# Low part of the chain's weight blocks on VectorE: two subtractions of 512 columns instead of one of 1024

## The chip, the cores and the metric

The kernel runs on one Trainium2 chip, on all 8 of its NeuronCores, each with its own share of the batch and no exchange between them. The metric is the time on the device in microseconds (us) from start to end of the slowest core.

## The reference, cut to what matters

The reference sends 64 sequences of 64 tokens of width 256 through four cross-attention layers against one context tensor: two narrow layers of 16 heads of 16 (L0, L1, the second with an MLP), an attention over channels (L2), and a layer (L3) with two wide cross attentions of 16 heads of 128 and an MLP.

```python
# a wide attention, used twice (n = 1, 2), then the MLP
h = _layer_norm(x, ln_scale, ln_offset)
qh = (h @ wq + bq); kh = (ctx @ wk + bk); vh = (ctx @ wv + bv)      # 16 heads of 128
kh, vh = [kh, bias_k], [vh, bias_v]                                  # one learned key and value more
weights = softmax(qh @ kh.T / sqrt(128))
x = x + (weights @ vh) @ wo + bo
x = x + gelu(_layer_norm(x, ...) @ w_fc1 + b_fc1) @ w_fc2 + b_fc2
```

Everything is float32. The kernel keeps that accuracy on TensorE by splitting each operand into a high part (a copy rounded to the type float32r) and a low part (the operand minus its high part), and by adding three products: high by high, low by high, high by low.

## The kernel before, in words

Each core holds 8 sequences (512 tokens). Most weights come through one "chain" of 28 blocks of 128 x 1024 floats (list CHAIN): blocks 0 to 3 for the narrow layers, 4 to 7 for the first MLP, 8 to 15 for the first wide attention (wide0), 16 to 23 for the second (wide1), 24 to 27 for the last MLP. A block passes three stations:

- SyncE (SP) loads it into chain_raw, which has 2 slots, once the low part of the block two before is done (load_chain).
- ScalarE (ACT) writes the high part, chain_hi, of 4 slots (chain_high_part, L1013).
- VectorE (DVE) writes the low part, chain_lo = chain_raw - chain_hi, in one TENSOR_TENSOR of 1024 columns with both inputs in SBUF (chain_low_part, L1327), and counts the semaphore chain_low up. TensorE (PE) waits for that semaphore before it uses the block.

The key and value weights of the wide attentions come as 16 further blocks ("kv"). Their low part is made by GpSimd (POOL): kv_lo (L1762), a subtraction of 1024 columns, right behind it kv_shift (L1768), one of 256 columns, and then a small copy of the learned key (L1776). POOL also does the subtraction of the row maximum in the narrow attentions (probs, L1783), the normalising of the wide softmax (probs_wide, L1805), the bias rows (x<-x,rows, L1751) and a small power (rstd, L1741).

Each engine has its own program, written out by hand. Where in it a block is split is set by one table for all engines (place_splits with the kinds "chain" and "kv"): in the narrow layers by slot, in an MLP by step, in the wide attentions by one of 27 steps, three for each pair of heads. DVE's part of a wide attention (wide under block.vector) does for each pair of heads: row_max and exp_wide of the first head (L1602, L1605; the latter frees the bank of scores, for which PE waits with the next scores, L857), row_sum and inv_sum (L1612, L1614; POOL's probs_wide waits for this), the same for the second head, head_lo of the pair before (L1621), and then the fills and splits of the three steps. So a chain_lo stands in DVE's row behind inv_sum and ahead of the next row_max or of a read of a finished value (L1341). PE turns probs_wide (L870), and attends with it (L884).

A chain split and a kv split fall in the same step at four places: blocks 11, 12 and 15 at steps 0, 3 and 15 of wide0, and block 18 at step 0 of wide1, with block 19 at step 1 right behind it.

Of the kernel before, what the change touches and what calls it, by code (L numbers as in the profile page):

```python
# [19 lines left out]
ALU = mybir.AluOpType  # L20
ACT = mybir.ActivationFunctionType
AX = mybir.AxisListType
F32 = mybir.dt.float32
# [40 lines left out]

BLOCK = 1024
CHAIN_RAW, CHAIN_SLOTS = 2, 4
KV_SLOTS = 2
KV_BLOCK = BLOCK + 2 * 2 * WHD
KV_ALONE = 6
# [100 lines left out]
def wait_count(engine, semaphore, value):  # L170

    if value > 0:
        engine.wait_ge(semaphore, value)
# [26 lines left out]
def cross_attention_stack(nc, a, out):  # L200
    with ExitStack() as ctx:
        def sbuf(name, shape, dtype=F32):
            return ctx.enter_context(nc.sbuf_tensor(name, shape, dtype))

        def sem(name):
            return ctx.enter_context(nc.semaphore(name))
# [9 lines left out]
        chain_raw, kv_raw = sbuf("chain_raw", [P, CHAIN_RAW, BLOCK]), sbuf("kv_raw", [P, KV_BLOCK])  # L216
        chain_hi, chain_lo = (sbuf(f"chain_{part}", [P, CHAIN_SLOTS, BLOCK], F32R) for part in ("hi", "lo"))
        kv_hi, kv_lo = (sbuf(f"kv_{part}", [P, KV_SLOTS, BLOCK], F32R) for part in ("hi", "lo"))
        kv_shift = sbuf("kv_shift", [P, KV_SLOTS, 2 * WHD])
        columns, rows = sbuf("columns", [P, COLUMN_COUNT]), sbuf("rows", [P, len(ROWS), D])  # L220
# [57 lines left out]
        def raw_slot(u):  # L278

            return 0 if u < KV_ALONE else u % 2  # L280

        def raw_of(u):
            return contexts[:].rearrange("p a t d -> p (a t d)")[:, 0:KV_BLOCK] if raw_slot(u) else kv_raw[:, :]

        def raw_loads(u):
            return sum(raw_slot(e) == raw_slot(u) for e in range(u + 1))

        def col(name, i=0):
            return columns[:, COLUMNS[name][0] + i:COLUMNS[name][0] + i + 1]
# [27 lines left out]
        def wide_head(i, h):  # L317
# [3 lines left out]
            if i == 0 or spare_at < 0:  # L321
                return head_hi[:, h % 2, :], head_lo[:, h % 2, :]
            if spare_at >= 2 * KV_SLOTS:
                return cT_hi[:, spare_at - 2 * KV_SLOTS, :], cT_lo[:, spare_at - 2 * KV_SLOTS, :]
            part = slice(spare_at % 2 * TOK, (spare_at % 2 + 1) * TOK)
# [8 lines left out]
        chain_high, chain_low, kv_high, kv_low, kv_shifted, learned_key = (sem(s) for s in (  # L334
            "chain_high", "chain_low", "kv_high", "kv_low", "kv_shifted", "learned_key"))
# [131 lines left out]
        def _(pe):  # L467
# [47 lines left out]
            def key_or_value(piece):  # L515
# [11 lines left out]
                if bank is turn_bank and u >= KV_UNITS // 2:  # L527
                    pe.wait_ge(w_turned_read, HEAD_PAIRS)
                hi, lo = kv_hi[:, u % KV_SLOTS, :], kv_lo[:, u % KV_SLOTS, :]
                k_hi, k_lo = (w[:, 0:TOK].rearrange("p (k n) -> p k n", k=KT) for w in (hi, lo))  # L530
# [473 lines left out]
        def _(act):  # L1004
# [11 lines left out]
            def kv_high_part(u):  # L1016
                act.wait_ge(kv_loaded[raw_slot(u)], 16 * raw_loads(u))
                wait_count(act, kv_full, PIECES * (u - KV_SLOTS + 1))
                nc.scalar.activation(kv_hi[:, u % KV_SLOTS, :], raw_of(u)[:, 0:BLOCK], ACT.Identity).then_inc(kv_high, 1)  # L1019
# [298 lines left out]
        def _(dve):  # L1318
            def split(*place):
                for kind, b in SPLIT.get(place, []):  # L1320
                    if kind == "chain":
                        chain_low_part(b)

            def chain_low_part(b):
                dve.wait_ge(chain_high, b + 1)
                at = b % CHAIN_SLOTS
                nc.vector.tensor_tensor(chain_lo[:, at, :], chain_raw[:, b % CHAIN_RAW, :], chain_hi[:, at, :].bitcast(F32),  # L1327
                                        ALU.subtract).then_inc(chain_low, 1)

            def fill(*place, pieces=slice(None)):  # L1330
                for piece in FILL.get(place, [])[pieces]:
# [326 lines left out]
            for s in range(2):  # L1658
                scale_rows("ctx", s, c, c_norm)
            chain_low_part(0)  # L1660
            turned_low("ctx0", 0, c0T_hi, c0T_lo)
            dve.wait_ge(columns_loaded, 16)
# [8 lines left out]
            for m in range(KT):  # L1671
                last = nc.vector.tensor_scalar(bk_block[:, m, :], columns[:, COLUMNS["in_block"][0]:COLUMNS["in_block"][0] + QH],
                                               col("bk1", m), None, ALU.mult)
            last.then_inc(bk_ready, 1)
            chain_low_part(1)
            given_low_part("x0", 1, xT_hi, xT_lo)
            dve.wait_ge(zeroed, 2)
# [285 lines left out]
```

## Time and profile before

| | us |
|---|---|
| runs of the kernel, in the order taken | 445.14, 430.67, 442.10 |
| median of the three | 442.1 |
| the profiled execution, its own time | 431.25 |
| span of its slowest core (core 7), first to last instruction | 429.3 |
| spans of its 8 cores | 424.5 to 429.3 |
| mean granted TensorE clock of the cores, as a share of full speed | 0.966 to 0.984 |

The difference between 431.25 and 429.3 is time ahead of the first and behind the last instruction. All rows below are of core 7 unless they say otherwise. In a timeline a row reads: start, duration, engine, line, operation, what is written <- what is read, shape, count, and in brackets how long the engine stood idle before it and what ended that. A recorded duration runs from the time an instruction starts on its engine to its end, so it includes time in which it is held up by something else. The next instruction on the same engine can start a little before the recorded end.

### The profile page before, as it was taken

The numbers are of one execution on the slowest core, as the hardware profiler recorded it, in microseconds if no ns is written. First come the engines' busy times: TensorE is split into PE (matmuls) and PEld (weight loads), VectorE is DVE, ScalarE is ACT, GpSimd is POOL, SyncE is SP. The second block draws the span as 40 slices with busy tenths as digits, with TensorE's granted clock in tenths as the row PEclk, the third lists the DMA queues.
The fourth block names the chain that finished last, engine by engine and source line by source line (L and its number), as shares of the span: only waits on it lengthen the run. The fifth ranks groups of instructions, "written<-read, shape, count | busy, mean of one in ns | idle before, by whom it ended". The sixth has DMA issues, their size and how long they took to land.

```text
span 429.3 us, 9762 instructions; the slowest of 8 cores (424.5 to 429.3 us)
## 1 busy us (share of the span) xinstructions
PE 396.5 (92%) x3938; PEld 346.5 (81%) x3938; DVE 256.3 (60%) x533; ACT 234.2 (55%) x442; POOL 129.3 (30%) x135
## 2 busy tenths in 40 slices
PE   6798999998999999888999999998879999998797
PEld 5687887887998766667988988897669898887797
DVE  6568678584757647647644456547375354764743
ACT  3578735836676455456364364535455544664562
POOL 3375232731130302225432251434152410120300
PEclk9589999999999999999999999998889999999699
DMA  7747240130114200603321304212131011111001
GB/s 153 240 122 183 78 140 8 42 108 2 52 57 156 82 2 0 191 6 124 124 64 63 124 2 142 106 56 96 48 100 50 2 50 50 53 51 50 0 2 50
DMA packets 9996, 32.51 MB, mean 76 GB/s; under 512 B 1312, under 2 KB 3168, under 8 KB 9952
## 3 DMA queue, kind: packets, MB, share of 16 engines
q1 hardware_dynamic: 9952, 31.88, 24.2%
q8 instruction: 32, 0.52, 0.5%
q14 instruction: 12, 0.10, 0.1%
HBM read 30.31 MB, written 0.52 MB: 72 GB/s over the span
## 4 chain that ended last, share of the span: by engine, by line
PE 75%; DVE 11%; ACT 5%; issue 4%; DMA 2%; POOL 2%; SPq 0%; ACTq 0%; DVEq 0%; POOLq 0%
PE bank L488 38%; PE bank L904 9%; PE bank L737 5%; PE bank L857 4%; PE bank L634 3%; PE bank L884 3%; PE bank L604 3%; DVE x_norm L1370 2%; DMA mask_bytes<-in_mask 2%; PE bank L792 2%; DVE chain_lo L1327 2%; PE bank L472 2%; PE bank L870 1%; PE bank L614 1%; PE bank L811 1%
## 5 line engine op out<-in xcount | busy, mean ns | idle before, releaser
L1327 DVE TENSOR_TENSOR chain_lo<-chain_raw,chain_hi 128x1024 fp32r<-128x1024 f32 x28 | 43.8, 1568 | 16.8 <-ACT chain_hi L1013 16.8
L1805 POOL TENSOR_TENSOR probs_wide<-exp_wide,inv_sum 128x256 f32<-128x256 f32 x32 | 20.6, 645 | 108.1 <-DVE inv_sum L1614 108.1
L488 PE MATMUL bank<-xT_hi,chain_hi 128*128 128x256 f32 (+1 forms) x148 | 41.8, 366 | 4.0 <-issue 1.8
L488 PE MATMUL bank<-xT_lo,chain_hi 128*128 128x256 f32 (+1 forms) x148 | 38.7, 345 | 0.4 <-DVE xT_lo L1384 0.2
L488 PE MATMUL bank<-xT_hi,chain_lo 128*128 128x256 f32 (+1 forms) x148 | 38.4, 343 | 0.0
L1219 ACT ACTIVATE q_wide<-bank,columns 128x512 f32<-128x512 f32 x32 | 22.0, 688 | 26.4 <-PE bank L488 25.1
L1602 DVE TENSOR_REDUCE row_max<-bank 128x4 f32<-128x260 f32 x32 | 13.3, 414 | 38.1 <-PE bank L857 38.1
L1762 POOL TENSOR_TENSOR kv_lo<-kv_raw,kv_hi 128x1024 fp32r<-128x1024 f32 x11 | 26.3, 2388 | 29.1 <-ACT kv_hi L1019 29.0
L1741 POOL TENSOR_TENSOR rstd<-rstd,minus_half 128x2 f32<-128x2 f32 x14 | 10.2, 728 | 78.9 <-DVE rstd L1363 78.9
L1013 ACT ACTIVATE chain_hi<-chain_raw 128x1024 fp32r<-128x1024 f32 x28 | 29.4, 1049 | 7.0 <-DMA chain_raw<-in_chain 6.5
L1225 ACT ACTIVATE exp_wide<-exp_wide 128x260 f32<-128x260 f32 x32 | 13.5, 421 | 35.4 <-DVE exp_wide L1605 35.1
L488 PEld LDWEIGHTS bank<-xT_hi,chain_hi 128*128 128x128 f32 x148 | 25.0, 204 | 7.8 <-issue 6.5
L488 PE MATMUL bank<-kv_hi,cT_hi 128*128 128x256 f32 x128 | 27.4, 296 | 2.5 <-DVE late_store L1341 0.9
L488 PEld LDWEIGHTS bank<-xT_lo,chain_hi 128*128 128x128 f32 x148 | 26.7, 204 | 3.7 <-DVE xT_lo L1377 0.5
L488 PEld LDWEIGHTS bank<-xT_hi,chain_lo 128*128 128x128 f32 x148 | 26.8, 204 | 2.6
L1783 POOL TENSOR_TENSOR probs<-probs,row_max 128x512 f32<-128x512 f32 x16 | 17.8, 1115 | 30.7 <-DVE row_max L1436 30.7
L488 PE MATMUL bank<-kv_hi,cT_lo 128*128 128x256 f32 x128 | 25.9, 284 | 0.0
L488 PE MATMUL bank<-kv_lo,cT_hi 128*128 128x256 f32 x128 | 25.9, 284 | 0.0
L1621 DVE SCALAR_TENSOR_TENSOR head_lo<-bank,columns,head_hi 128x256 fp32r<-128x256 f32 x52 | 21.6, 477 | 6.2 <-ACT head_hi L1241 5.6
L488 PEld LDWEIGHTS bank<-kv_hi,cT_hi 128*128 128x128 f32 x128 | 20.4, 192 | 5.3 <-DVE late_store L1341 1.5
L488 PE MATMUL bank<-cT_hi,kv_hi 128*128 128x512 f32 x64 | 22.2, 429 | 0.0
L1518 DVE TENSOR_TENSOR hidden_lo<-hidden,hidden_hi 128x512 fp32r<-128x512 f32 x16 | 11.8, 739 | 16.1 <-ACT hidden_hi L1169 16.1
(198 smaller groups left out, 1053.2 us busy)
## 6 DMA issues: line engine op xcount, KB each, us to landing
chain_raw<-in_chain SPq DMA_DIRECT2D x28, 512.0 KB, 4.1
kv_raw<-in_kv SPq DMA_DIRECT2D x11, 768.0 KB, 5.4
contexts<-in_kv SPq DMA_DIRECT2D x5, 768.0 KB, 5.5
v_there<-v_here SPq DMA_DIRECT2D x8, 128.0 KB, 4.3
rows<-in_rows SPq DMA_DIRECT2D x1, 640.0 KB, 8.1
contexts<-in_ctx SPq DMA_DIRECT2D x2, 256.0 KB, 3.9
x_norm<-in_xT SPq DMA_DIRECT2D x1, 512.0 KB, 10.7
early_store<-in_ctxT SPq DMA_DIRECT2D x1, 512.0 KB, 13.2
```

The costliest lines, as they stand in the source:

```text
L488: mm = pe.matmul(to, stationary(left, k), moving(right, k), start=(n == 0 and k == 0), stop=(n == len(parts) - 1 and k == depth - 1))
L737: mm = pe.matmul(bank[:, first:first + D], left[:, at % HIDDEN_DEPTH, i * HALF + t * P:i * HALF + (t + 1) * P], right[:, (2 * j + i) % 4, ...
L857: mm = pe.matmul(score_banks[0][HALVES[t % 2], at:at + KEYS], q_wide[:, h % 2, t * P + j * SEQ:t * P + (j + 1) * SEQ], key_store(u)[:, h % ...
L904: mm = pe.matmul(wide_out_banks[s][:, u * D:(u + 1) * D], left[:, t * P:(t + 1) * P], right[:, h % 4, :], start=(h == 0 and u == 0 and k = ...
L1013: nc.scalar.activation(chain_hi[:, b % CHAIN_SLOTS, :], chain_raw[:, b % CHAIN_RAW, :], ACT.Identity).then_inc(chain_high, 1)
L1219: nc.scalar.activation(q_wide[:, h % 2, :], front[0][:, :], ACT.Identity, bias=col(f"bq_w{i}", h)).then_inc(front_read[0], 1)
L1225: nc.scalar.activation(here, here, ACT.Exp, scale=WIDE_SCALE).then_inc(w_exped, 1)
L1327: nc.vector.tensor_tensor(chain_lo[:, at, :], chain_raw[:, b % CHAIN_RAW, :], chain_hi[:, at, :].bitcast(F32), ALU.subtract).then_inc(chai ...
L1621: last = nc.vector.scalar_tensor_tensor(out=of_sequence(low, j), in0=bank.rearrange("p (t n) -> p t n", n=SEQ), scalar=col(f"bias_v_w{i}", ...
L1762: nc.gpsimd.tensor_tensor(kv_lo[:, at, :], raw_of(u)[:, 0:BLOCK], kv_hi[:, at, :].bitcast(F32), ALU.subtract).then_inc(kv_low, 1)
L1783: nc.gpsimd.tensor_tensor(probs[:, at, :, :], probs[:, at, :, :], top, ALU.subtract).then_inc(shifted, 1)
L1805: nc.gpsimd.tensor_tensor(probs_wide[:, h % 2, :, :], exp_wide[:, h % 2, :, 0:SEQ], inv, ALU.mult).then_inc(w_normed, 1)
```

## The change

One constant is new (CHAIN_PART = 512), and chain_low_part issues two TENSOR_TENSOR in place of one, the first for columns 0 to 511 of the block and the second for columns 512 to 1023. There is still one wait ahead of both, and chain_low is still counted up once, behind the second. Nothing else differs.

```diff
 BLOCK = 1024
 CHAIN_RAW, CHAIN_SLOTS = 2, 4
+CHAIN_PART = BLOCK // 2
...
             def chain_low_part(b):
                 dve.wait_ge(chain_high, b + 1)
                 at = b % CHAIN_SLOTS
-                nc.vector.tensor_tensor(chain_lo[:, at, :], chain_raw[:, b % CHAIN_RAW, :], chain_hi[:, at, :].bitcast(F32),
-                                        ALU.subtract).then_inc(chain_low, 1)
+                for first in range(0, BLOCK, CHAIN_PART):
+                    part = slice(first, first + CHAIN_PART)
+                    last = nc.vector.tensor_tensor(chain_lo[:, at, part], chain_raw[:, b % CHAIN_RAW, part],
+                                                   chain_hi[:, at, part].bitcast(F32), ALU.subtract)
+                last.then_inc(chain_low, 1)
```

VectorE's row of instructions around block 11, at step 0 of wide0, before and then now (bank holds the scores of a head, exp_wide the shifted and exponentiated ones):

```order
L1612 TENSOR_REDUCE row_sum<-exp_wide 128x4
L1614 RECIPROCAL inv_sum<-row_sum 128x4
L1327 TENSOR_TENSOR chain_lo<-chain_raw,chain_hi 128x1024
L1602 TENSOR_REDUCE row_max<-bank 128x4
L1605 TENSOR_TENSOR exp_wide<-bank,row_max 128x260
```

```order
L1616 TENSOR_REDUCE row_sum<-exp_wide 128x4
L1618 RECIPROCAL inv_sum<-row_sum 128x4
L1330 TENSOR_TENSOR chain_lo<-chain_raw,chain_hi 128x512 x2
L1606 TENSOR_REDUCE row_max<-bank 128x4
L1609 TENSOR_TENSOR exp_wide<-bank,row_max 128x260
```

Nothing has moved; the one block has become two instructions in the same place, and the lines behind the edit have numbers that are higher by 4.

VectorE's row around blocks 18 and 19, at steps 0 and 1 of wide1, before and then now:

```order
L1605 TENSOR_TENSOR exp_wide<-bank,row_max 128x260
L1612 TENSOR_REDUCE row_sum<-exp_wide 128x4
L1614 RECIPROCAL inv_sum<-row_sum 128x4
L1327 TENSOR_TENSOR chain_lo<-chain_raw,chain_hi 128x1024 x2
L1602 TENSOR_REDUCE row_max<-bank 128x4
```

```order
L1609 TENSOR_TENSOR exp_wide<-bank,row_max 128x260
L1616 TENSOR_REDUCE row_sum<-exp_wide 128x4
L1618 RECIPROCAL inv_sum<-row_sum 128x4
L1330 TENSOR_TENSOR chain_lo<-chain_raw,chain_hi 128x512 x4
L1606 TENSOR_REDUCE row_max<-bank 128x4
```

Two blocks in a row have become four instructions in a row. The rows of the other four engines hold the same instructions in the same order as before.

## Rows read from the trace of the kernel before

**Rows 1.** The page, part 1: busy time, share of the span, instructions.

```profile
PE 396.5 (92%) x3938; PEld 346.5 (81%) x3938; DVE 256.3 (60%) x533; ACT 234.2 (55%) x442; POOL 129.3 (30%) x135
```

**Rows 2.** The page, part 4: the chain that ended last, by engine.

```profile
PE 75%; DVE 11%; ACT 5%; issue 4%; DMA 2%; POOL 2%; SPq 0%; ACTq 0%; DVEq 0%; POOLq 0%
```

**Rows 3.** VectorE's instructions on chain_lo: ns min/median/max, first and last start.

```profile
L1327 DVE TENSOR_TENSOR chain_lo<-chain_raw,chain_hi x28: 1209/1230/2868, 9.6 to 406.2; 128x1024 fp32r<-128x1024 f32 x28
```

**Rows 4.** Timeline of VectorE, 132 to 138 us, with GpSimd idle.

```profile
133.18 0.68 DVE L1518 TENSOR_TENSOR hidden_lo<-hidden,hidden_hi 128x512 fp32r<-128x512 f32 x1
133.78 2.36 DVE L1327 TENSOR_TENSOR chain_lo<-chain_raw,chain_hi 128x1024 fp32r<-128x1024 f32 x2
136.10 0.69 DVE L1518 TENSOR_TENSOR hidden_lo<-hidden,hidden_hi 128x512 fp32r<-128x512 f32 x1
```

**Rows 5.** Timeline of all engines, 308 to 325 us: blocks 18 and 19.

```profile
310.31 2.39 POOL L1762 TENSOR_TENSOR kv_lo<-kv_raw,kv_hi 128x1024 fp32r<-128x1024 f32 x1
...
310.92 4.54 DVE L1327 TENSOR_TENSOR chain_lo<-chain_raw,chain_hi 128x1024 fp32r<-128x1024 f32 x2 [1.26 <-ACT chain_hi L1013]
...
312.66 1.71 POOL L1768 TENSOR_TENSOR kv_shift<-kv_raw 128x256 f32<-128x256 f32 x1
...
314.32 1.20 POOL L1776 COPY early_store<-columns 128x16 f32<-128x16 f32 x1
...
316.40 0.70 PE L857 MATMUL bank<-late_store,q_wide 128*64 128x65 f32 x16 [2.30 <-DVE exp_wide L1605]
```

**Rows 6.** GpSimd's instructions on kv_shift: ns min/median/max.

```profile
L1768 POOL TENSOR_TENSOR kv_shift<-kv_raw x11: 719/778/1722, 32.5 to 312.7; 128x256 f32<-128x256 f32 x11
```

**Rows 7.** Timeline of all engines, 190 to 204 us: block 11.

```profile
190.85 0.61 POOL L1805 TENSOR_TENSOR probs_wide<-exp_wide,inv_sum 128x256 f32<-128x256 f32 x1 [1.87 <-DVE inv_sum L1614]
...
191.42 2.35 POOL L1762 TENSOR_TENSOR kv_lo<-kv_raw,kv_hi 128x1024 fp32r<-128x1024 f32 x1
...
192.03 2.83 DVE L1327 TENSOR_TENSOR chain_lo<-chain_raw,chain_hi 128x1024 fp32r<-128x1024 f32 x1 [1.26 <-ACT chain_hi L1013]
...
193.74 1.70 POOL L1768 TENSOR_TENSOR kv_shift<-kv_raw 128x256 f32<-128x256 f32 x1
194.78 0.42 DVE L1602 TENSOR_REDUCE row_max<-bank 128x4 f32<-128x260 f32 x1
...
195.39 0.21 POOL L1776 COPY early_store<-columns 128x16 f32<-128x16 f32 x1
...
195.81 0.71 PE L857 MATMUL bank<-early_store,q_wide 128*64 128x65 f32 x16 [1.54 <-DVE exp_wide L1605]
```

**Rows 8.** Timeline of all engines, 376 to 382 us: block 24.

```profile
377.85 1.23 DVE L1327 TENSOR_TENSOR chain_lo<-chain_raw,chain_hi 128x1024 fp32r<-128x1024 f32 x1
377.94 1.61 POOL L1805 TENSOR_TENSOR probs_wide<-exp_wide,inv_sum 128x256 f32<-128x256 f32 x1 [2.41 <-DVE inv_sum L1614]
...
379.60 0.44 PE L870 MATMUL bank<-ident,probs_wide 128*128 128x128 f32 x2 [0.74 <-POOL probs_wide L1805]
```

**Rows 9.** Timelines of VectorE and GpSimd: block 3, and the covers behind blocks 3 and 12.

```profile
37.00 1.23 DVE L1327 TENSOR_TENSOR chain_lo<-chain_raw,chain_hi 128x1024 fp32r<-128x1024 f32 x1
...
43.91 0.59 DVE L1421 COPY v_block<-v_there 64x256 f32<-64x256 f32 x2 [1.68 <-DMA v_there<-v_here]
...
37.02 2.10 POOL L1783 TENSOR_TENSOR probs<-probs,row_max 128x512 f32<-128x512 f32 x1 [2.48 <-DVE row_max L1436]
...
206.92 0.69 DVE L1341 TENSOR_TENSOR early_store<-bank,kv_shift 128x512 f32<-128x512 f32 x1 [2.22 <-PE bank L488]
```

**Rows 10.** The chain that ended last, in order of time: start, us, what.

```profile
196.51 2.95 PE bank L488 x12
...
317.11 4.53 PE bank L488 x12
```

**Rows 11.** Windows of core 7 behind blocks 18 and 19: granted clock is the third number from the end.

```profile
318.00:324.00 6.00, 6.00 (x27) 5.03 (x26) 2.97 (x8) 2.92 (x5) 3.19 (x4) 0.75 0.20 73
```

**Rows 12.** Windows of core 5, behind its block 11, same columns.

```profile
192.00:198.00 6.00, 5.79 (x35) 4.90 (x36) 3.60 (x11) 3.56 (x8) 1.22 (x2) 0.72 0.69 217
```

## The prediction

> **What bounds the kernel now.** I read the page first, its busy shares and its chain of waits. TensorE is busy for 396.5 of 429.3 us, and VectorE for 256.3 [rows 1]. Of the chain of work that ended last TensorE holds 75% and VectorE 11% [rows 2]. So TensorE's work sets the time, and VectorE only counts where TensorE stands still for it. The change touches one group, chain_lo, so I listed VectorE's instructions on that tile: 28 of them, 1209 ns at least, 1230 in the middle, but up to 2868 [rows 3]. The same subtraction of 1024 columns can't take 1.2 us here and 2.9 there by itself; something holds it. For that I laid VectorE's and GpSimd's timelines side by side around each of the 28, and this is where the prediction comes from.
>
> **What the side-by-side shows.** At block 11 VectorE's instruction starts at 192.03, while GpSimd's kv_lo (191.42 + 2.35) runs to 193.77. It ends at 194.86, that is 1.09 after kv_lo's end: it stood still till GpSimd was done and then ran at its normal pace [rows 7]. The reverse holds for kv_shift, which starts at 193.74 and takes 1.70, where it takes 0.72 undisturbed [rows 6, 7]: it stood for about 0.98, till VectorE was done. So two such instructions, both reading two operands from SBUF, exclude each other for a whole instruction. What matters most is who comes next when both have something queued. Blocks 18 and 19 stand directly behind one another on VectorE, 4.54 us for the pair from 310.92. GpSimd's kv_lo ends at 312.70. kv_shift is recorded from 312.66 to 314.37 and needs 0.72 of that, so it ran from about 313.65, before block 19 and after block 18, though block 19's operands were there. The small copy behind it, 0.21 undisturbed, took 1.20 and ended at 315.52, after block 19 (315.46) [rows 5 to 7]. The two engines alternate, instruction by instruction. Today there is one place per block at which GpSimd can come in, its end; the change adds a second one in its middle.
>
> **The change, part by part.** It removes 28 instructions of 1024 columns and adds 56 of 512; order, waits and semaphores stay, and chain_low still comes behind the last half.
>
> Undisturbed cost: hidden_lo is a 512-column subtraction of the same kind, recorded at 0.68, and the next instruction starts 133.78 - 133.18 = 0.60 behind it. Two blocks take from 133.78 to 136.10, 1.16 each [rows 4]. Two halves take 2 x 0.60 = 1.20, so 0.04 more for each block, 28 x 0.04 = 1.1 us more on VectorE. It is on TensorE's path at few blocks: I count 0.05 for block 2, for which TensorE waits, and nothing for the others, behind which VectorE next waits for another engine or TensorE has work of its own. The Trainium skill would charge more (VectorE: DVE Perf Modes, the section on the TRN2 errata, SBUF-src ops pay a fixed extra latency per instruction): an fp32 tensor_tensor of N columns takes (N + 151) / 0.96 ns, so each further instruction would cost 0.16 us. By that rule the 28 blocks give 4.4 us of VectorE time and the blocks on the path about 0.6 more than I count. No row here shows that much, as consecutive instructions overlap.
>
> Disturbed cost, block by block.
> - Block 11. GpSimd has kv_lo, kv_shift and the copy in a row. Now: kv_lo ends 193.77, VectorE's block 194.86, and row_max starts at 194.78. With halves: the first ends about 0.55 after kv_lo, at 194.32; kv_shift comes in, 0.65 to 0.72; the second half takes 0.55 to 0.6 and ends near 195.55. That is +0.7 for VectorE, and its row_max and exp_wide follow directly. TensorE had stood idle for 1.54 for that exp_wide when its scores began at 195.81 [rows 7], so the whole +0.7 reaches TensorE. **+0.7.**
> - Blocks 18 and 19. Now one GpSimd instruction comes in between; with four pieces kv_shift comes in behind the first and the copy behind the second. VectorE: 0.55, kv_shift 0.67, 0.55, copy 0.2, and 2 x 0.6, from 312.70 to 315.85 at the latest instead of 315.46. TensorE waits 2.30 for the exp_wide behind it [rows 5]. Between +0.1 (the copy finds no room) and +0.4, I take **+0.3**.
> - Block 24. Here GpSimd is the one on the path. Its probs_wide asks at 377.94, 0.09 after VectorE's block started, takes 1.61, and needs 0.61 [rows 7, 8]. It got in at 378.94. With halves it gets in 0.55 after 377.85, at 378.40, and is done 0.54 earlier. TensorE had stood for 0.74 for it, so it gains all: **-0.5**. VectorE's second half then ends 0.7 later, and it next waits for TensorE anyway.
> - Blocks 12 and 15 look like block 11, but behind them VectorE next stands idle for 2.22 for TensorE (the row of block 12 stands for both) [rows 9]. +0.7 against a cover of 2.22: nothing, and 0.7 each if that cover were gone.
> - Block 3. GpSimd's probs asks 0.02 after the block's start and is held for about 1.06 (2.10 against 1.04); with halves it ends 0.5 earlier, and VectorE's second half waits for it, +1.05. Behind it VectorE has its row of maxima; the first slack is 1.68 at 43.91 [rows 9], and TensorE is busy with attention all through. I take 0, with bounds of -0.5 and +1.05.
> - Block 1 meets a GpSimd copy of cT_hi that asks about 0.6 after the start, just where the first half ends. Either order leaves TensorE fed. Nothing.
> - The other blocks with long records (2, 5, 27) wait for a GpSimd instruction with nothing of GpSimd's queued behind it. A cut in the middle has nobody to let in.
>
> Sum: 0.7 + 0.3 + 0.05 - 0.5 = +0.55. The profiled execution took 431.25 us, so I get **431.8 us**. The median shown is 442.1, with runs of 430.67, 442.10 and 445.14; the profiled one stands at the low end, and a median like the one shown would be 442.65 by the same +0.55.
>
> **The rivals.**
>
> *TensorE's clock (slower).* Behind the wait at blocks 18 and 19 the granted clock is 0.75 of full in 318 to 324 us [rows 11], a part of it at 1.2 GHz, the lower of two levels. The twelve matmuls there took 4.53 us where twelve of the same kind behind block 11 took 2.95 [rows 10], so one such fall costs 1.6 us. It came after TensorE had stood idle for 2.30. Behind block 11 core 7 stood for 1.54 and didn't fall, while core 5 did, 0.72 in 192 to 198 [rows 12]. With +0.7 the wait becomes 2.24, nearly that of blocks 18 and 19. From this point on the slowest core pays 1.6 more there: 433.4. Against it: core 7 need not be caught, and core 5 has 5 us to spare. Chance 0.22. It is slower than before, but far from 2%.
>
> *No way in at the half.* If VectorE's second half, queued right behind the first, keeps GpSimd out, nothing changes at block 24 and nothing at 11: +0.05 to +0.3, 431.5. Blocks 18 and 19 speak against it. The Trainium skill (SBUF — State Buffer, section Who interferes with whom) says that the engine that starts first has the pair of ports for the whole instruction; by that rule the room at the half exists, as the trace of blocks 18 and 19 agrees, kv_shift having come in at about 313.65. Chance 0.1.
>
> *GpSimd's earlier finish pays (faster).* GpSimd's held instructions end about 0.5 earlier at blocks 3, 11, 12, 15, 18 and 24. If those at 3 and 24 both count and block 11's delay is caught elsewhere: -1.0, 430.2. Chance 0.08.
>
> *Every delay lands (slower).* If no cover holds: 1.05 at block 3, 0.7 at each of 11, 12, 15 and 24, 0.4 at 18 and 19, 1.1 for all cuts, together 5.35, and two falls of the clock of 1.6 on top, 8.55, to 439.8. Nothing in the idle times speaks for it. Chance 0.05.
>
> **How the numbers follow.** The forecast has 0.55 and spans 430.8 to 432.6. Two per cent, about what a measurement of this kernel can tell from no change, is 8.6 us, and only the last rival comes near it. So within 2% 0.95, slower 0.03, faster 0.02. The range starts at 429.5, a little below the faster rival. Above, the unknown terms reach 433.4 by the clock, but the runs shown lie up to 445.14 for the kernel before, which is more than any term of mine; to hold a median taken like the one shown, the range goes to 445.
>
> **What would show it right or wrong.** In the changed profile chain_lo has 56 records, 0.68 where nothing disturbs. At block 11 kv_shift should be about 1.2 instead of 1.70, with VectorE's second half held by it, and the row_max 3.4 instead of 2.75 behind the block's start. At block 24 probs_wide should take about 1.1 instead of 1.61. If kv_shift and probs_wide keep 1.70 and 1.61, GpSimd didn't get in at the half and my two main terms are void. If VectorE's pieces cost more than 0.60 each undisturbed, the small term is wrong. If TensorE's wait at 195.81 doesn't grow, the path at block 11 was misread.

## The result: 0.3% slower, with TensorE's clock as the largest term

| | before | changed |
|---|---|---|
| median of all runs, us | 432.75 (20 runs) | 433.18 (20 runs) |
| median of the undisturbed runs, us | 431.55 (11 runs) | 432.51 (13 runs) |
| ratio of the undisturbed runs | 1 | 1.0031, 95% interval 1.0017 to 1.0045 |
| profiled execution: spans of the 8 cores, us | 424.5 to 429.3 | 426.1 to 429.9 |

In some executions of either kernel two or more cores of a die run 10 us or more longer at a lower granted clock; the ratios leave these executions out, and where four experiments had such a die in every run, the spans of the other die (the undisturbed one) are compared. The ratio means about 1.3 us more (0.7 to 1.9), where the forecast's sum had +0.55: the sign of the sum was right, its size less than half. The median of 433.18 lies within the stated range and the change within 2%. The forecast time, 431.8, lies below the 432.75 of the kernel before, since it was counted from one execution of 431.25.

The rows of the changed kernel are of core 6, its slowest. All line numbers behind the edit are 4 higher on VectorE and GpSimd, 1 on the others. First VectorE's instructions on chain_lo, and its timeline at 130 to 137 us where GpSimd is idle (they answer to [rows 3, 4]).

```profile
L1330 DVE TENSOR_TENSOR chain_lo<-chain_raw,chain_hi x56: 675/689/2346, 10.2 to 409.6; 128x512 fp32r<-128x512 f32 x56
```

```profile
131.28 0.68 DVE L1522 TENSOR_TENSOR hidden_lo<-hidden,hidden_hi 128x512 fp32r<-128x512 f32 x1
131.87 2.49 DVE L1330 TENSOR_TENSOR chain_lo<-chain_raw,chain_hi 128x512 fp32r<-128x512 f32 x4
134.28 0.69 DVE L1522 TENSOR_TENSOR hidden_lo<-hidden,hidden_hi 128x512 fp32r<-128x512 f32 x1
```

56 instructions of 0.69 now. Four of them in a row take 134.28 - 131.87 = 2.41 where two whole blocks took 2.32: 0.045 for each cut.

Then the timeline of all engines at block 11 (it answers to [rows 7]).

```profile
189.50 2.36 POOL L1766 TENSOR_TENSOR kv_lo<-kv_raw,kv_hi 128x1024 fp32r<-128x1024 f32 x1
...
190.11 3.43 DVE L1330 TENSOR_TENSOR chain_lo<-chain_raw,chain_hi 128x512 fp32r<-128x512 f32 x2 [1.26 <-ACT chain_hi L1014]
...
191.81 1.17 POOL L1772 TENSOR_TENSOR kv_shift<-kv_raw 128x256 f32<-128x256 f32 x1
192.94 0.67 POOL L1780 COPY early_store<-columns 128x16 f32<-128x16 f32 x1
...
193.46 0.42 DVE L1606 TENSOR_REDUCE row_max<-bank 128x4 f32<-128x260 f32 x1
...
194.49 1.16 PE L858 MATMUL bank<-early_store,q_wide 128*64 128x65 f32 x16 [2.14 <-DVE exp_wide L1609]
...
195.58 1.22 PE L489 MATMUL bank<-xT_hi,chain_hi 128*128 128x512 f32 x2
```

kv_shift takes 1.17 instead of 1.70: it came in behind VectorE's first half. The block takes 3.43 instead of 2.83, row_max starts 3.35 instead of 2.75 behind its start, and TensorE stands idle for 2.14 instead of 1.54. The last two rows are the surprise: the sixteen score matmuls take 1.16 instead of 0.71, and the next pair 1.22, where such a pair takes about 0.7 at the full clock. TensorE has come out of its wait at the lower clock. In windows of core 6, and behind them of core 7 of the same execution, whose wait is as long (the granted clock is the third number from the end):

```profile
192.00:198.00 6.00, 3.86 (x46) 3.15 (x39) 5.19 (x12) 2.30 (x6) 2.22 (x3) 0.66 0.64 221
198.00:204.00 6.00, 6.00 (x28) 5.08 (x27) 1.04 (x4) 3.50 (x5) 1.91 (x2) 0.78 0.00 1
```

```profile
192.00:198.00 6.00, 2.96 (x99) 2.48 (x99) 4.56 (x5) 2.76 (x6) 4.43 (x4) 1.00 0.15 37
198.00:204.00 6.00, 6.00 (x33) 5.18 (x33) 3.52 (x11) 4.95 (x9) 2.50 (x3) 1.00 0.46 185
```

So it happens on some cores and not on others. Again of core 6, the timelines at block 24 (to [rows 8]) and at blocks 18 and 19 (to [rows 5]):

```profile
380.09 1.71 DVE L1330 TENSOR_TENSOR chain_lo<-chain_raw,chain_hi 128x512 fp32r<-128x512 f32 x2
380.19 1.07 POOL L1809 TENSOR_TENSOR probs_wide<-exp_wide,inv_sum 128x256 f32<-128x256 f32 x1 [2.42 <-DVE inv_sum L1618]
...
381.31 0.44 PE L871 MATMUL bank<-ident,probs_wide 128*128 128x128 f32 x2 [0.22 <-POOL probs_wide L1809]
```

```profile
312.36 2.41 POOL L1766 TENSOR_TENSOR kv_lo<-kv_raw,kv_hi 128x1024 fp32r<-128x1024 f32 x1
...
312.97 4.69 DVE L1330 TENSOR_TENSOR chain_lo<-chain_raw,chain_hi 128x512 fp32r<-128x512 f32 x4 [1.26 <-ACT chain_hi L1014]
...
314.72 1.19 POOL L1772 TENSOR_TENSOR kv_shift<-kv_raw 128x256 f32<-128x256 f32 x1
...
316.25 0.27 POOL L1780 COPY early_store<-columns 128x16 f32<-128x16 f32 x1 [0.35 <-PE bank L885]
...
318.61 0.70 PE L858 MATMUL bank<-late_store,q_wide 128*64 128x65 f32 x16 [2.45 <-DVE exp_wide L1609]
```

At block 24 probs_wide takes 1.07 instead of 1.61, and TensorE's wait falls from 0.74 to 0.22. At blocks 18 and 19 TensorE's wait grows by 0.15, from 2.30 to 2.45. From the end of kv_lo to the end of the last piece VectorE took 2.89 (314.77 to 317.66) instead of 2.76. The small copy waited for TensorE first (L885, 0.35) and then ran from 316.25 to 316.52, just past the end of the second piece at 316.45. The third piece was recorded at its undisturbed 0.68, so the copy cost VectorE nothing.

To see where the time went I compared, core by core, the start of the n-th matmul with that of the n-th of the other kernel; all cores run the same 3938 in the same order. A stretch between two of them takes the same time on every core to about 0.05 us, except where the clock differs. The matmuls 1300 to 1420 hold block 11, 2620 to 2760 blocks 18 and 19, 3450 to 3500 block 24, 144 to 168 blocks 2 and 3.

| stretch (matmuls) | before, clock held | changed, clock held | the same with the clock lower for a while | cores of 8 with a lower clock, before / changed |
|---|---|---|---|---|
| blocks 2 and 3 (144 to 168) | 4.01 | 4.08 | 4.7 or 5.6 / 5.6 | 3 / 3 |
| block 11 (1300 to 1420) | 13.53 | 14.14 | 15.06 / 15.5 to 17.0 | 1 / 5 |
| blocks 18 and 19 (2620 to 2760) | 13.15 | 13.28 | 14.7 / 14.85 | 5 / 7 |
| block 24 (3450 to 3500) | 7.03 | 6.50 | | 0 / 0 |

What the cut itself does is +0.07, +0.61, +0.13 and -0.53, together +0.3. Elsewhere the stretches are equal to within 0.1 where the clock held, so the rest of the 1.3 must be clock: of eight cores four more have a fall at block 11, at 1.3 to 2.9 us each, and two more at blocks 18 and 19, at 1.6. Two executions alone can't weigh these falls; the counts over all kernels follow behind the experiments.

### The profile page after: what moved, and what is told of

The parts are those of the page before. It is cut to its first block, busy times and chain, and to the rows that moved or that the text cites. A ratio compares the mean times of both kernels' runs of the same rounds, so it can differ in the third digit from the quotient of the medians.

```text
span 429.9 us, 9790 instructions; the slowest of 8 cores (426.1 to 429.9 us)
## 1 busy us (share of the span) xinstructions
PE 394.6 (92%) x3938; PEld 344.8 (80%) x3938; DVE 262.5 (61%) x561; ACT 233.5 (54%) x442; POOL 126.6 (29%) x135
## 4 chain that ended last, share of the span: by engine, by line
PE 75%; DVE 12%; ACT 5%; issue 4%; POOL 2%; DMA 2%; SPq 0%; ACTq 0%; POOLq 0%; DVEq 0%
PE bank L489 39%; PE bank L905 9%; PE bank L738 5%; PE bank L858 4%; PE bank L635 3%; DVE chain_lo L1330 3%; PE bank L885 3%; DVE x_norm L1374 2%; PE bank L605 2%; PE bank L793 2%; DMA chain_raw<-in_chain 2%; PE bank L473 2%; PE bank L871 1%; PE bank L615 1%; PE bank L812 1%
## 5 line engine op out<-in xcount | busy, mean ns | idle before, releaser
L1330 DVE TENSOR_TENSOR chain_lo<-chain_raw,chain_hi 128x512 fp32r<-128x512 f32 x56 | 49.8, 931 | 20.2 <-ACT chain_hi L1014 20.2
L1031 ACT ACTIVATE early_store<-bank,columns 128x512 f32<-128x512 f32 x18 | 12.4, 687 | 17.8 <-PE bank L489 17.7
```

The lines of the kernel that those rows point to most:

```text
L1330: last = nc.vector.tensor_tensor(chain_lo[:, at, part], chain_raw[:, b % CHAIN_RAW, part], chain_hi[:, at, part].bitcast(F32), ALU.subtract)
```

## The experiments

All are edits of the kernel before. Where blocks are cut, chain_low_part takes the edges of its pieces from a function, and the edits are given by it:

```diff
+def CHAIN_EDGES(b):
+    return [0, BLOCK // 2, BLOCK] if b == 11 else [0, BLOCK]
...
             def chain_low_part(b):
                 dve.wait_ge(chain_high, b + 1)
                 at = b % CHAIN_SLOTS
-                nc.vector.tensor_tensor(chain_lo[:, at, :], chain_raw[:, b % CHAIN_RAW, :], chain_hi[:, at, :].bitcast(F32),
-                                        ALU.subtract).then_inc(chain_low, 1)
+                edges = CHAIN_EDGES(b)
+                for first, end in zip(edges[:-1], edges[1:]):
+                    part = slice(first, end)
+                    last = nc.vector.tensor_tensor(chain_lo[:, at, part], chain_raw[:, b % CHAIN_RAW, part],
+                                                   chain_hi[:, at, part].bitcast(F32), ALU.subtract)
+                last.then_inc(chain_low, 1)
```

**Block 11 alone** (e1_only11, the diff above).

> Block 11 alone is cut in two halves, the other 27 stay whole. Theory (the clock): the cut keeps VectorE 0.6 us longer at block 11 (row_max starts 3.35 instead of 2.75 behind the block's start), TensorE stands idle 0.6 longer before its next scores, and behind this wait more cores get the lower clock than the one of eight of the kernel before: the stretch from 193 to 207 us takes 14.1 where the clock holds, 15.5 to 17 where it falls, on 3 or more of 8 cores. In all +1.0 to +1.7 us (ratio 1.002 to 1.004), as much as the whole change or more, since block 24's gain is missing. Rival (many small costs): block 11 is only one of 28, its cut gives +0.6 at most and no more falls than before, ratio 1.001 or less.

Measured on the undisturbed die, over all runs: mean span of a core 428.4 us, against 426.9 of the kernel before beside it (standard error 0.3 each). The stretch of block 11 took 14.13 on one core and 15.5 to 15.7 on three of the four, as the theory has it.

**All but block 11** (e2_not11).

```diff
-    return [0, BLOCK // 2, BLOCK] if b == 11 else [0, BLOCK]
+    return [0, BLOCK] if b == 11 else [0, BLOCK // 2, BLOCK]
```

> All blocks but 11 are cut. Theory (the clock): the stretch from 193 to 207 us is back at 13.5 with at most 1 or 2 of 8 cores at the lower clock; block 24 gives its 0.53 back, blocks 18 and 19 cost 0.15, block 2 0.07: -0.3 us, ratio 0.999 to 1.000. Rival (many small costs): the other 27 cuts carry the loss, ratio 1.002 to 1.003.

Measured: 426.9 against 426.9, the stretch back at 13.53 on three cores, one fall (14.95). The other 27 cuts come out at nothing together. That is a balance and not 27 times nothing: the clock was lower at blocks 18 and 19 on all four cores, and block 24 gave its 0.53 back. The counts below come back to this.

**Both again, for a ratio** (e11_only11_again, e12_not11_again: the same kernels).

> Block 11 alone cut, the kernel of e1_only11, for which one die was disturbed in every run, so that no ratio came out. Theory: +1.5 us, ratio 1.003 to 1.004, on the cores of e1_only11's quiet die 428.4 against 426.9. Rival: 1.001.

> All blocks but 11 cut, the kernel of e2_not11, again for a ratio. Theory: -0.3 us to 0, ratio 0.999 to 1.000. Rival (many small costs): 1.002 to 1.003.

Measured: block 11 alone 1.0059 (1.0039 to 1.0079), with the clock lower on 5 of 8 cores; all the others 1.0003 (0.9981 to 1.0024), lower on 2 of 8. The one block costs as much as the change or more, the other 27 on balance nothing that shows. 1.0059 is above the 1.003 to 1.004 that was expected. Both kernels with all blocks but 11 cut carry 0.35 us that neither the whole change nor e10_defer_halves has: near 277 us VectorE starts late_store (L1351) 0.28 late, for no wait that the profile shows, and TensorE stands for it 1.28 instead of 0.93, on every undisturbed core.

**Block 24 alone** (e3_only24, the condition b == 24), and **in unequal pieces** (e5_24small).

> Block 24 alone is cut. Theory: GpSimd's probs_wide gets in behind the first half, takes 1.07 instead of 1.61, and TensorE gets on 0.53 earlier, with nothing else changed: -0.5 us, ratio 0.9988. Rival (the gain is lost further on, in a wait for another engine or at the fall of the clock near 400 us): ratio 1.000.

Measured: 426.1 against 426.9, and 6.49 to 6.50 in the stretch of block 24 on all four undisturbed cores. The 0.53 is kept to the end; the mean span says -0.9 with an error of 0.4.

```diff
-    return [0, BLOCK // 2, BLOCK] if b == 24 else [0, BLOCK]
+    return [0, 64, BLOCK] if b == 24 else [0, BLOCK]
```

> Block 24 alone is cut, into 64 and 960 columns. Theory (GpSimd comes in at the first end of a VectorE instruction): the first piece is over at about the time GpSimd asks, so probs_wide takes about 0.65 instead of 1.61 and TensorE gets on 0.75 to 0.95 earlier (its own wait there was 0.74 to 0.98), against 0.53 for two halves. Rival (the second piece is already in when GpSimd asks): probs_wide takes 1.6 and nothing is gained.

Measured: ratio 0.9963 (0.9933 to 0.9992), the stretch 6.06, 0.97 less than before. In its timeline, on core 5:

```profile
378.25 1.72 DVE L1336 TENSOR_TENSOR chain_lo<-chain_raw,chain_hi 128x64 fp32r<-128x64 f32 x2
378.34 0.61 POOL L1815 TENSOR_TENSOR probs_wide<-exp_wide,inv_sum 128x256 f32<-128x256 f32 x1 [2.42 <-DVE inv_sum L1624]
...
378.87 0.60 PE L876 MATMUL bank<-ident,probs_wide 128*128 128x128 f32 x4
```

The row of VectorE holds both pieces. probs_wide takes 0.61, its undisturbed time, and TensorE no longer waits between its turns. So GpSimd comes in at the first end of a VectorE instruction: with two pieces both times, the place of the first end sets its wait, and not the number of pieces.

**The front alone** (e4_front, b < 6).

> Blocks 0 to 5 alone are cut, those of the first 85 us. Theory: +0.07 at block 2, nothing at blocks 0, 1, 3, 4 and 5: ratio 1.000. Rival (the start is disturbed, as GpSimd's mask and cast operations get in between the halves of blocks 0 and 1): up to +1.0 us, ratio 1.002.

Measured: 427.2 against 426.9, within the error of 0.4. Where the clock held, blocks 2 and 3 took 4.09 on two cores and 3.93 on a third. The front need not be where the time goes, but the mean span excludes the rival's 1.0 us only barely, and a few tenths not at all.

**Quarters** (e6_quarters, edges 0, 256, 512, 768, 1024 for all blocks).

> All 28 blocks are cut into four pieces of 256 columns. Theory: 0.06 more for each further piece, so an undisturbed block takes 1.42 in place of 1.30 and 1.23; at block 11 GpSimd's kv_shift and its small copy both come in, +0.9 against the whole block in place of +0.6, with more falls of the clock; at block 24 GpSimd comes in after 0.3: -0.8 in place of -0.53. In all +1.5 to +2.5, ratio 1.004 to 1.006. Rival (only the number of GpSimd instructions waiting counts, not the number of cuts): the same as two halves, ratio 1.003.

Measured: ratio 1.006 (1.0036 to 1.0084). At block 11 of core 7:

```profile
191.54 3.57 DVE L1336 TENSOR_TENSOR chain_lo<-chain_raw,chain_hi 128x256 fp32r<-128x256 f32 x4 [1.26 <-ACT chain_hi L1019]
...
193.25 0.91 POOL L1778 TENSOR_TENSOR kv_shift<-kv_raw 128x256 f32<-128x256 f32 x1
...
194.11 0.40 POOL L1786 COPY early_store<-columns 128x16 f32<-128x16 f32 x1
```

kv_shift comes in behind the first quarter (0.91) and the copy behind the second (0.40). The block takes 3.57, +0.74 against the whole block and less than the 0.9 expected. The third quarter, which started at 194.37 while the copy was still recorded, took 0.41 like the fourth: here too the copy cost VectorE nothing. At block 24 the stretch took 6.23, the expected 0.8 less.

**A longer wait without a cut** (e7_pad).

```diff
                 nc.vector.tensor_tensor(chain_lo[:, at, :], chain_raw[:, b % CHAIN_RAW, :], chain_hi[:, at, :].bitcast(F32),
                                         ALU.subtract).then_inc(chain_low, 1)
+                if b == 11:
+                    nc.vector.memset(x_norm[:, 0:3, 0:224], 0.0)
```

> No block is cut. Behind block 11 VectorE zeroes 128 x 672 elements of a tile that is idle there, some 0.6 us, which reads nothing and so doesn't meet GpSimd. Theory (TensorE's longer wait costs the clock): row_max at block 11 starts 0.6 later than before, TensorE's wait grows by as much, and the lower clock follows on about half of the cores as in the cut kernel; cores at full clock 1.2 to 1.5 us longer than those of before. Rival (the cut itself, or GpSimd coming in between, does the harm): +0.6 at most, falls on no more than one core in eight.

Measured: ratio 1.0038 (1.001 to 1.0067), the clock lower on 6 of 8 cores, and the mean span 428.4 against 426.7. On core 7:

```profile
191.24 2.83 DVE L1327 TENSOR_TENSOR chain_lo<-chain_raw,chain_hi 128x1024 fp32r<-128x1024 f32 x1 [1.26 <-ACT chain_hi L1013]
...
192.95 1.71 POOL L1770 TENSOR_TENSOR kv_shift<-kv_raw 128x256 f32<-128x256 f32 x1
...
194.16 0.62 DVE L1330 MEMSET x_norm<- 128x672 f32 x1
...
195.67 0.71 PE L857 MATMUL bank<-early_store,q_wide 128*64 128x65 f32 x16 [2.19 <-DVE exp_wide L1607]
```

Block and kv_shift are as in the kernel before (2.83 and 1.71); only TensorE's wait has grown, to 2.19, and the harm is the same. So the harm at block 11 needs neither the cut nor the meeting with GpSimd, only the longer wait of TensorE.

**The wait taken away** (e8_defer). No block is cut; on VectorE block 11 stands behind the next pair's row_max, exp_wide and sums, block 18 behind the first exp_wide of that pair, and block 19 behind its sums.

```diff
                     if gap < HEAD_PAIRS:
                         wide_shift(i, a)
+                        if (i, gap) == (1, 1):
+                            chain_low_part(18)
                         wide_invert_sums(i, a)
                         wide_shift(i, a + 1)
...
+                    if gap == 1:
+                        chain_low_part((11, 19)[i])
                     for step in range(3 * gap, 3 * gap + 3):
                         if (i, step) != (0, 3 * HEAD_PAIRS + 2):
                             fill(f"wide{i}", step)
-                            split(f"wide{i}", step)
+                            if gap > 0:
+                                split(f"wide{i}", step)
```

> No block is cut, three are moved on VectorE alone: block 11 behind the next pair's row_max, exp_wide and sums, block 18 behind the first row_max and exp_wide of the next pair, block 19 behind its sums. Theory: VectorE no longer stands still for kv_lo ahead of the row_max for which TensorE waits; TensorE's waits of 1.54 at block 11 and 2.30 at blocks 18 and 19 go, 3.4 us, and the falls of the clock behind them, on average 0.2 and 1.1 us: -3.5 to -4.5 us, ratio 0.990 to 0.992. Rival (the wait only changes its name: TensorE then waits for probs_wide or for block 18 itself): -1 us or less.

Measured: ratio 0.9873 (0.9851 to 0.9896), somewhat more gained than the expected 0.990 to 0.992. Its timeline at block 18, core 5:

```profile
309.61 0.73 POOL L1773 TENSOR_TENSOR kv_shift<-kv_raw 128x256 f32<-128x256 f32 x1
...
309.89 0.43 DVE L1602 TENSOR_REDUCE row_max<-bank 128x4 f32<-128x260 f32 x1 [3.28 <-PE bank L857]
...
310.70 1.22 DVE L1327 TENSOR_TENSOR chain_lo<-chain_raw,chain_hi 128x1024 fp32r<-128x1024 f32 x1
...
310.99 0.73 PE L857 MATMUL bank<-late_store,q_wide 128*64 128x65 f32 x16
...
311.97 0.73 PE L488 MATMUL bank<-xT_hi,chain_hi 128*128 128x512 f32 x2 [0.24 <-DVE chain_lo L1327]
```

VectorE now waits for TensorE (3.28) and not the other way round. TensorE's wait of 2.30 for exp_wide is gone, one of 0.24 for block 18 is new. The stretch of block 11 takes 11.96 instead of 13.53 and that of blocks 18 and 19 11.12 instead of 13.15 or 14.7, with the clock held on all 8 cores in both.

**The cut on top of it** (e10_defer_halves: e8_defer with all 28 blocks in halves) and **the better kernel** (e9_defer_24small: e8_defer with block 24 as 64 and 960).

> The moved blocks of e8_defer with the whole change on top: all 28 in halves. Theory (the change costs only where a cut block stands ahead of a row_max for which TensorE waits): block 11's cost and the falls behind it are gone, block 24's 0.53 is left: 0.3 to 0.6 us faster than e8_defer, ratio 0.985 to 0.988, and the stretch of block 11 takes 11.96 on all cores. Rival (a cut costs wherever GpSimd is near): 1 to 1.5 us slower than e8_defer, ratio 0.990 or more.

> The moved blocks 11, 18 and 19 of e8_defer and block 24 cut into 64 and 960 columns, as in e5_24small. Theory (the two gains lie at different waits of TensorE and add up): e8_defer's 0.987 and 1.0 us more, ratio 0.983 to 0.986; the stretch of block 24 takes 6.06 us, those of 11 and of 18 and 19 take 11.96 and 11.12 on all cores. Rival (they don't add up): as e8_defer, 0.987.

Measured: with halves 0.9872 (0.9829 to 0.9914), beside e8_defer's 0.9873. The interval still holds the rival's 0.990, so the ratio alone doesn't decide; the stretches do: 11.95 to 11.96 at block 11 on all cores, 11.2 at blocks 18 and 19, 6.50 at block 24, no lower clock in the first two. The same 28 cuts, and the loss isn't there. The further 0.3 to 0.6 us of gain that was expected doesn't show: the mean span of a core is 421.8 against 421.9 of e8_defer, with errors of 0.3 and 0.2. e9_defer_24small measured 0.9838 (0.9812 to 0.9864), with stretches of 11.95, 11.13 and 6.06: the two gains add up, and this kernel beats both.

How often the clock was lower in the stretch of block 11, over all profiled executions and their undisturbed cores:

| TensorE's wait at block 11 | kernels | cores with a lower clock there |
|---|---|---|
| 1.54 (as before) | before, e2, e3, e4, e5, e12 | 7 of 36 |
| 2.1 to 2.3 | changed, e1, e6, e7, e11 | 24 of 36 |
| none | e8, e9, e10 | 0 of 24 |

The same count at blocks 18 and 19, where the cut in halves makes TensorE's wait only 0.15 longer:

| TensorE's wait at blocks 18 and 19 | kernels | cores with a lower clock there |
|---|---|---|
| 2.30 (as before) | before, e1, e3, e4, e5, e7, e11 | 24 of 44 |
| 2.44 (halves) | changed, e2, e12 | 19 of 20 |
| 2.71 (quarters) | e6 | 8 of 8 |
| none | e8, e9, e10 | 0 of 24 |

So these two blocks do what block 11 does. Their stretch takes 14.77 in the mean over the 20 cores with halves, and 14.03 over the 44 with whole blocks: +0.74, of which 0.13 is the cut and 0.61 the clock. Block 24 works the other way, and by more than its own 0.53. In the stretch around 400 us (matmuls 3730 to 3800), where every core has the lower clock for a while, the mean is 14.70 over 32 cores with block 24 in halves and 15.15 over 40 with it whole, another -0.45; the matmuls in between take the same time.

With the means over all these cores the whole change adds up to +0.07 (blocks 2 and 3), +1.47 (block 11, 15.29 against 13.82), +0.27 with an error of 0.2 (matmuls 2490 to 2540, a further place where the clock falls on some cores), +0.74 (blocks 18 and 19), -0.53 and -0.45 (block 24): +1.6. The mean span of an undisturbed core is 428.2 in the changed kernel over its 20 runs, and 426.6 to 426.9 in the three groups of runs of the kernel before, so 1.3 to 1.6 more.

## Why the prediction was right and wrong, step by step

- *What bounds the kernel, and the alternation of the two engines at the end of an instruction*: held. Every row named beforehand came out: kv_shift 1.17 (forecast 1.2), row_max 3.35 behind the block's start (3.4), probs_wide 1.07 (1.1). The unequal pieces of block 24 show it by a number of their own, 0.61. The Trainium skill (SBUF — State Buffer, section Who interferes with whom) says that the engine that comes first keeps the shared ports for its whole instruction. The trace agrees: GpSimd's kv_shift took 1.70 behind a VectorE instruction of 1024 columns and 1.17 behind one of 512.
- *The undisturbed cut*: 0.04 forecast, 0.045 measured.
- *Block 11*: +0.7 forecast, +0.61 measured, since kv_shift held VectorE up for 0.58 (192.41 to 192.99) and not for 0.65 to 0.72. *Block 24*: -0.5 and -0.53. *Block 3, 12 and 15*: nothing, as forecast. *Block 2*: 0.05 and 0.07.
- *Blocks 18 and 19*: +0.3 forecast, +0.13 measured. I charged VectorE 0.2 for the small copy behind the second piece. The copy did end just behind that piece, and the next piece was not delayed.
- **The sum is the step that failed.** It put TensorE's clock at nothing. The fall stood only among the rivals, as *TensorE's clock*, with a chance of 0.22 and the words that core 7 need not be caught. A term that strikes a core with some probability belongs into the sum at its expected value, and more so where the slowest of eight cores counts. At block 11 the falls went from 7 of 36 cores to 24 of 36, and the mean stretch grew by 1.47, of which 0.61 is the cut: 0.86 us of clock. The rival had this place and its price of 1.6 right (one fall cost 1.3 to 1.6, on a few cores 2.8), and its waiting time too (2.24 forecast, 2.14 measured). What it left out is that the wait at blocks 18 and 19 grew as well: there the falls went from 24 of 44 to 19 of 20, 0.61 us more. Nor did the forecast have the 0.45 us that block 24 gives back around 400 us. Held clock +0.3, these three +1.0 and the 0.27 at 2490 to 2540 make +1.6 on a mean core, where +0.55 was forecast.
- *The time as a number*: 431.8 was counted from one execution of 431.25. The median of the kernel before, over 20 runs, is 432.75. One profiled execution isn't the median, and a forecast that differs from before by less than that says more as a difference.
- *No way in at the half*: refuted. *GpSimd's earlier finish pays*: only at block 24. *Every delay lands*: refuted, as the stretches that hold blocks 3, 12 and 15 are equal but for the 0.07.

Block 11 alone came out at 1.0059 and the whole change, which holds it, at 1.0031. The intervals (1.0039 to 1.0079, 1.0017 to 1.0045) overlap, the first rests on four undisturbed executions, and the mean span of an undisturbed core is 428.2 in both, so the runs don't tell the two apart. For e8_defer the stretches give 3.6 us with the clock held, and the falls that it avoids about 0.3 + 0.9, together 4.8. The mean span fell by as much, from 426.7 to 421.9; the 5.5 of the ratio is the slowest core's, and what that core gains beyond the mean isn't taken apart here. For all blocks but 11 the terms give -0.17, with the late late_store +0.2, where the mean span said 0.0 in e2_not11 and +0.5 with an error of 0.25 in e12_not11_again. Open stays why the gain of block 24 didn't show in the total of e10_defer_halves.

## What to carry to other kernels

Cutting an instruction that shares a port with another engine's opens a door in its middle. Look which engine the bound one waits for: if for the one behind the door, cut and put the first end where it asks; if for the one that is cut, leave it whole, or better, move it behind the work that is waited for. And count a longer wait of TensorE twice, once for itself and once for what it does to the clock, at every place where the wait grows, also where it grows by little: of the harm at blocks 18 and 19 the wait is 0.13 and the clock 0.61.

## What the runs showed of the hardware

Behind a wait of TensorE of 1.54 us at block 11 the clock held on 29 of 36 cores; behind one of 2.1 to 2.3 us it fell on 24 of 36. At blocks 18 and 19 it fell behind 2.30 us on 24 of 44 cores, behind 2.44 us on 19 of 20. In e7_pad nothing but that wait was changed, from 1.54 to 2.19, and the mean core took 1.7 us longer (428.4 against 426.7), more than twice what was added to the wait. What exactly decides on which core it falls isn't shown by these runs.

Where VectorE and GpSimd both have instructions queued that read SBUF, a waiting GpSimd instruction comes in between two VectorE instructions that stand directly behind one another: kv_shift took 1.70, 1.17 and 0.91 us where the VectorE instruction in front of it had 1024, 512 and 256 columns.
